# Attention in a fused block: the first group in two halves of queries, and value products in seven bursts a group for ten

**Trace summary.** The page is one execution under the profiler, slowest core; times in us unless marked ns, Lnnn a source line. Parts: engine busy times, 40 slices in busy tenths (PEclk is TensorE's granted clock), DMA queues, the critical chain, the costliest instruction groups (busy, mean ns, idle before and its releaser), DMA issues.

```text
span 3139.5 us, 57282 instructions
## 1 busy us (share of the span) xinstructions
PE 2999.9 (96%) x18244; PEld 1635.6 (52%) x18244; DVE 2555.7 (81%) x8322; ACT 2172.3 (69%) x4801; POOL 1566.8 (50%) x2190
## 2 busy tenths in 40 slices
PE   5899999999999999999999999999999999999987
PEld 4534555555555555555555555555555555555434
DVE  3788888888888888888888888888888888888862
ACT  3377677777777777777777777777777777777664
POOL 5444554555454554545555454455555555454322
PEclk8899999999999999999999999999999999999997
DMA  4253442532433343342433443343343443333321
GB/s 113 43 83 66 81 90 59 99 82 67 90 79 82 80 86 77 76 93 63 93 86 69 87 79 84 75 96 71 71 99 61 87 90 74 85 76 78 76 50 35
DMA packets 201573, 245.54 MB, mean 78 GB/s; under 512 B 68153, under 2 KB 102457, under 8 KB 201273
## 3 DMA queue, kind: packets, MB, share of 16 engines
q1 hardware_dynamic: 201273, 241.89, 37.6%
HBM read 53.48 MB, written 51.38 MB: 33 GB/s over the span
## 4 chain that ended last, share of the span: by engine, by line
PE 68%; DVE 13%; POOL 6%; issue 6%; ACT 5%; DMA 1%; SPq 1%; POOLq 0%; DVEq 0%; ACTq 0%
PE ps_y L631 14%; PE ps_s L604 14%; PE ps_m L611 11%; PE ps_d L679 6%; DVE ps_m L824 6%; PE ps_d L682 6%; PE ps_d L685 6%; PE ps_d L691 4%; PE ps_d L672 3%; ACT pt_sb L721 3%; PE ps_d L695 2%; PE ps_d L638 2%; DVE dif_sb L854 2%; DVE ka_sb L848 2%; POOL pt_sb L941 1%
## 5 line engine op out<-in xcount | busy, mean ns | idle before, releaser
L721 ACT ACTIVATE pt_sb<-ps_s 128x512 f32<-128x512 f32 (+3 forms) x3072 | 1469.2, 493 | 844.3 <-PE ps_s L604 833.0
L824 DVE CUSTOM_DVE_ANT_0 ps_m<-ps_m,mask_sb 128x512 f32<-128x512 f32 (+3 forms) x3072 | 1682.3, 568 | 410.8 <-PE ps_m L611 380.7
L604 PE MATMUL ps_s<-qr_sb,kr_sb 99*128 99x512 bf16 (+3 forms) x3072 | 1007.3, 331 | 39.0 <-ACT pt_sb L721 29.2
L611 PE MATMUL ps_m<-kr_sb,qr_sb 96*128 96x512 bf16 (+3 forms) x3072 | 997.8, 328 | 35.4 <-DVE mx_sb L824 32.1
L941 POOL TENSOR_SCALAR_AFFINE_SELECT pt_sb<-pt_sb 128x512 f32<-128x512 f32 x512 | 329.8, 644 | 838.3 <-ACT pt_sb L721 837.7
L631 PE MATMUL ps_y<-pt_sb,v_sb 128*32 128x512 f32 (+3 forms) x6144 | 631.8, 499 | 1.2 <-POOL pt_sb L941 1.2
L604 PEld LDWEIGHTS ps_s<-qr_sb,kr_sb 99*128 99x128 bf16 x3072 | 294.5, 96 | 643.8 <-ACT pt_sb L721 317.5
L611 PEld LDWEIGHTS ps_m<-kr_sb,qr_sb 96*128 96x128 bf16 x3072 | 301.9, 98 | 299.4 <-DVE mx_sb L824 84.6
L824 DVE DVE_READ_ACCUMULATOR2_ANT mx_sb<- 128x1 f32 x3072 | 427.8, 139 | 0.0
L679 PE MATMUL ps_d<-ka_sb,wk_sb 128*128 128x256 f32 x1024 | 305.3, 395 | 3.5 <-DVE ka_sb L848 3.4
L682 PE MATMUL ps_d<-wr_sb,dif_sb 128*128 128x256 f32 x1024 | 304.4, 385 | 0.3 <-ACT ka_sb L749 0.3
(11 more groups left out here) (77 smaller groups left out, 3302.3 us busy)
## 6 DMA issues: line engine op xcount, KB each, us to landing
kr_sb<-part_sb SPq DMA_DIRECT2D x384, 128.0 KB, 4.4
qr_sb<-part_sb SPq DMA_DIRECT2D x384, 128.0 KB, 4.7
y_way<-yt_sb SPq DMA_DIRECT2D x128, 256.0 KB, 2.7
sw_sb<-qb_sb SPq DMA_DIRECT2D x496, 64.0 KB, 2.0
x_sb<-x SPq DMA_DIRECT2D x64, 256.0 KB, 2.8
yn_sb<-y_way SPq DMA_DIRECT2D x64, 256.0 KB
den_sb<-r_way SPq DMA_DIRECT2D x64, 256.0 KB
out<-x_sb SPq DMA_DIRECT2D x64, 256.0 KB, 2.2
```

What stands on the lines that cost most here:

```text
L604: eng.matmul(ps_s[:, slot % NS, 0:width], kr_sb[0:KR + NP, n % RS, j, kb * P:(kb + 1) * P], qr_sb[0:KR + NP, n % RS, j, q0:q0 + width], st ...
L611: eng.matmul(ps_m[:, u % NM, 0:width], qr_sb[0:KR, n % RS, j, i * P:(i + 1) * P], kr_sb[0:KR, n % RS, j, piece * QC:piece * QC + width], s ...
L721: eng.activation(pt_sb[:, tick % PT, j, 0:width], ps_s[:, slot % NS, 0:width], ACT.Exp, scale=SCALE).then_inc(exped, 1)
L824: eng.tensor_tensor_reduce(ps_m[:, u % NM, 0:width], ps_m[:, u % NM, 0:width], mask_sb[:, m0:m0 + width], 1.0, -3e38, ALU.add, ALU.max, mx ...
```

**Old kernel.**

| | before |
|---|---|
| median of 3 runs | 3143.84 us |
| the profiled execution, its own time | 3140.99 us |
| its span | 3139.5 us |
| PE (TensorE) busy | 2999.9 us, 96% |
| DVE (VectorE) busy | 2555.7 us, 81% |
| ACT (ScalarE) busy | 2172.3 us, 69% |
| POOL (GpSimd) busy | 1566.8 us, 50% |
| share of PE in the chain that ended last | 68% |
| PE in 40 slices of the span, in tenths | 5899999999999999999999999999999999999987 |

**Task.**

```python
def ffn(x):   # DIM = 256
    x_prev = jnp.concatenate([jnp.zeros((B, 1, C), x.dtype), x[:, :-1, :]], axis=1)
    xr = mu_r * x + (1.0 - mu_r) * x_prev
    xk = mu_k * x + (1.0 - mu_k) * x_prev
    r = jax.nn.sigmoid(xr @ W_r)
    return r * (jnp.square(jax.nn.relu(xk @ W_k)) @ W_v)

def attn(x):  # H = 16, HS = 16, T = 1024
    q, k, v = split((x @ W_qkv + b_qkv).reshape(b, t, H, 3 * HS).transpose(0, 2, 1, 3))
    q, k = _apply_rope(q, cos, sin), _apply_rope(k, cos, sin)
    att = jnp.einsum('bhqd,bhkd->bhqk', q, k) / sqrt(16)
    att = jax.nn.softmax(jnp.where(causal, att, -1e9), axis=-1)
    y = jnp.einsum('bhqk,bhkd->bhqd', att, v).transpose(0, 2, 1, 3).reshape(b, t, c)
    return y @ W_proj + b_proj

x = x + 0.5 * ffn(_layernorm(x))
x = x + attn(_layernorm(x))
x = x + 0.5 * ffn(_layernorm(x))
```

**Patch.** Two things are changed together.

The order of the start. The 16 units of maxima that the first four query tiles of group 0 need come first, from slot -53; their rows are copied by transfers of their own (`part`), which wait for two chunks of batch 0 and not for four, and their negated maxima go to the score matmuls by a path of their own (`h_fin`, `h_T`, `h_copy`, `h_rows`). The 16 scores of the first half (ticks 0 to 3) then stand at slots -25 to -10, and those of ticks 4 to 11 at slots 16 to 47 as before; no scores stand at slots 0 to 15. The other 32 units of group 0 stand at -33 to -2, and the 48 of group 1 at -1 to 34, in 36 slots. The start has 120 slots before slot 0 for 160. The first half of batch 0 goes ahead of its second half, and the feed-forward part and the projections of batch 1 start later (slot -8 for -60). The loads of batch 2 are issued inside the slots.

The bursts. The ticks 4 to 9 go two by two, so a group has seven bursts for ten. A tick of 128 queries shares the buffer of the tick of 256 ahead of it, so that three buffers suffice. A burst stands three slots after the scores of its last tick, as before.

```diff
-BURST_OF = {2, 10}
+BURSTS = [(0,), (1,), (2, 3), (4, 5), (6, 7), (8, 9), (10, 11)]
+PLACES = [(k, 0) if TICKS[k][1] != KQ * TICKS[k][0] + KQ - 1 else (k - 1, QC // 2) for k in range(NTK)]
+OWNERS = [k for k in range(NTK) if PLACES[k][0] == k]
...
-FIRST = -160
+NH = KQ * G
+UNITS_FIRST = [(i, j, piece) for i in (3, 0, 2, 1, 7, 4, 6, 5) for j in range(G) for piece in range(i // KQ + 1)]
+FIRST = -120
+HALF_MAX = -53
+REST_MAX = -33
+HALF_SCORE = -25
+
+
+def unit_slot(u):
+
+    if u < NH:
+        return HALF_MAX + u
+    if u < NU:
+        return REST_MAX + u - NH
+    if u < 2 * NU:
+        first = REST_MAX + NU - NH
+        return first + (u - NU) * (MAX_FROM + 2 * NU - first) // NU
+    return MAX_FROM + u
+
+
+def score_slot(s):
+
+    return HALF_SCORE + s if s < NH else s
...
         if b == 0:
-            return FIRST + 5 * c
+            return FIRST + 5 * c + 12 * (c // 2)
         if b == 1:
-            return -60 + 20 * c
+            return -8 + 16 * c
...
                     if b == 0:
-                        t = -50 + 18 * c if pair else FIRST + 32 + 6 * c
+                        t = -28 + 12 * c if pair else FIRST + 16 + 6 * c + 10 * (c // 2)
...
+            if n == 0:
+                s("DVE", "h_fin", n, 0.8, HALF_MAX + NH)
+                s("PE", "h_T", n, 0.5, HALF_MAX + NH, ("h_fin", n, 3))
+                s("ACT", "h_copy", n, 0.3, HALF_MAX + NH, ("h_T", n, 1))
+                s("SP", "h_rows", n, 1, HALF_MAX + NH, ("h_copy", n, 1))
...
+        def place_of(tick):
+
+            n, k = divmod(tick, NTK)
+            owner, column = PLACES[k]
+            u = n * len(OWNERS) + OWNERS.index(owner)
+            n, k = divmod(u - PT, len(OWNERS))
+            last = OWNERS[k + 1] if k + 1 < len(OWNERS) else NTK
+            return u % PT, column, n * NTK + last
...
+        for n in range(n_groups):
+            for burst in BURSTS[:-1] if n == n_groups - 1 else BURSTS:
+                ticks = [n * NTK + k for k in burst]
+                PV_SLOT[score_slot(ticks[-1] * G) + G + PV_AT] = ticks
...
+                        for dst, n, t in ((kr_sb, 1, BY_PART_K[k]), (qr_sb, 0, BY_PART_Q[k])):
+                            eng.dma_start(dst[t * HS:(t + 1) * HS, 0, :, 0:QC], part_sb[0:64, part, 0, n, 0:QC]).then_inc(half_in, 16)
...
                         pv_j = eng.matmul(ps_y[32 * j:32 * j + 32, QC - width:QC], v_sb[:, b % 2, kb, col:col + 32],
-                                          pt_sb[:, tick % PT, j, 0:width], start=(kb == 0), stop=(kb == KQ * (qc + 1) - 1))
+                                          pt_sb[:, buffer, j, column:column + width], start=(kb == 0), stop=(kb == KQ * (qc + 1) - 1))
                 pv_j.then_inc(pved, len(ticks))
...
-                tick = slot // G - 1
-                if slot % G == PV_AT and 0 <= tick < n_ticks - 1 and tick % NTK not in BURST_OF:
-                    pv((tick - 1, tick) if tick % NTK - 1 in BURST_OF else (tick,))
+                if slot in PV_SLOT:
+                    pv(PV_SLOT[slot])
...
                 act.wait_ge(scored, slot + 1)
-                act.wait_ge(pved, tick - PT + 1)
-                eng.activation(pt_sb[:, tick % PT, j, 0:width], ps_s[:, slot % NS, 0:width], ACT.Exp, scale=SCALE).then_inc(exped, 1)
+                buffer, column, done = place_of(tick)
+                act.wait_ge(pved, done)
+                eng.activation(pt_sb[:, buffer, j, column:column + width], ps_s[:, slot % NS, 0:width], ACT.Exp, scale=SCALE).then_inc(exped, 1)
```

More of the change, by code:

```diff
@@ L79, in step @@
     def step(self, engine, name, i, cost, start, *after):
-        turn = 0 if name[0] in "my" else 1 if name[:4] == "rows" else 2
+        turn = 0 if name[0] in "myh" else 1 if name[:4] in ("rows", "part") else 2
         early = start - self.EARLY if turn == 2 else start
@@ L133, in describe @@
                 i = b * NCH + c
-                t = FIRST + 24 + 6 * c if b == 0 else (b - 1) * BSLOTS - 10 + 18 * c
+                t = FIRST + 12 + 6 * c + 10 * (c // 2) if b == 0 else (b - 1) * BSLOTS - 10 + 18 * c
+                t_v = t + 100 if b else HALF_MAX - 14 + 3 * c
                 s("DVE", "a_st0", i, 0.33, t, ("f_xadd", self.ffn_at[b, c, 0], 2), ("a_st1", i - 1, 0))
@@ L141, in describe @@
                 s("ACT", "a_xn", i, 0.48, t, ("a_T", i, 1), ("a_V", i - NCH, 1), ("r_QK", (b - 1) * 2 * NCH + NCH + c, 1))
-                s("PE", "a_V", i, 4, t + 100, ("a_xn", i, 2))
-                s("ACT", "a_vc", i, 0.5, t + 100, ("a_V", i, 1))
+                s("PE", "a_V", i, 4, t_v, ("a_xn", i, 2))
+                s("ACT", "a_vc", i, 0.5, t_v, ("a_V", i, 1))
                 s("POOL", "a_bias", i, 1.2, t + 40, ("a_x1", i, 1), ("b_add", 0, 1))
@@ L167, in describe @@
                 part = ("r_hi", "r_mid", "r_low")[TERMS_Q[BY_PART_Q[t]]]
-                s("SP", f"rows{t}", n, 1.6, max(FIRST, at - 2 * GSLOTS + 1 + 3 * t), (part, last, 2),
+                if n == 0:
+                    s("SP", f"part{t}", n, 1, FIRST + t, (part, NCH // 2 - 1, 2), (f"part{t - 1}", n if t else -1, 0))
+                s("SP", f"rows{t}", n, 1.6, max(FIRST, at - 2 * GSLOTS + (20 if n == 1 else 1) + 3 * t), (part, last, 2),
                   (f"rows{t - 1}", n if t else -1, 0))
[L170 to L173, removed]
+            if n == 0:
+                s("DVE", "h_fin", n, 0.8, HALF_MAX + NH)
+                s("PE", "h_T", n, 0.5, HALF_MAX + NH, ("h_fin", n, 3))
+                s("ACT", "h_copy", n, 0.3, HALF_MAX + NH, ("h_T", n, 1))
+                s("SP", "h_rows", n, 1, HALF_MAX + NH, ("h_copy", n, 1))
+            maxima = at - LEAD if n else NH - LEAD
+            s("DVE", "m_fin", n, 0.9, maxima + 1)
+            s("PE", "m_T", n, 0.5, maxima + 4, ("m_fin", n, 4))
+            s("ACT", "m_copy", n, 0.3, maxima + 4, ("m_T", n, 1))
+            s("SP", "m_rows", n, 1, maxima + 4, ("m_copy", n, 1))
             for qc in range(NQC):
@@ L194, in describe @@
         s("DVE", "b_add", 0, 0.5, 1, ("b_P", 0, 1))
-        for i in range(min(nb, XR) * NCH):
+        for i in range(2 * NCH):
             self.slots["load", i] = FIRST - 20
-            self.steps.pop(("load", i), None)
+        for i in range(2 * NCH, min(nb, XR) * NCH):
+            s("SP", "load", i, 1, 4 * (i - 2 * NCH))
     READER = {"f_T": "f_xn", "f_K": "f_relu", "f_R": "f_tanh", "f_V": "f_u", "a_T": "a_xn", "r_QK": "r_b0",
-              "a_V": "a_vc", "p_P": "xp", "m_T": "m_copy", "b_P": "b_add"}
+              "a_V": "a_vc", "p_P": "xp", "m_T": "m_copy", "h_T": "h_copy", "b_P": "b_add"}
     def can_make(self, name, i, slot):
@@ L205, in can_make @@
         _, _, _, early_too, after_too = self.steps[self.READER[name], i]
-        later = slot + (8 if slot < MAX_FROM else 3)
+        later = slot + (8 if slot < REST_MAX else 3)
         return early <= slot and early_too <= slot + 4 and self.ready(slot, after) and self.ready(
@@ L219, in apart @@
             return math.ceil(lag * 0.4)
-        return math.ceil(lag * 0.5) if slot < MAX_FROM else lag
+        return math.ceil(lag * 0.5) if slot < HALF_MAX else lag
     def place(self):
@@ L237, in place @@
             for e in self.RATE:
-                boost = 2.5 if slot < MAX_FROM or slot >= self.nb * BSLOTS else 1.7 if slot < 0 else 1.0
+                boost = 2.5 if slot < HALF_MAX or slot >= self.nb * BSLOTS else 1.7 if slot < NH else 1.0
                 credit[e] = min(credit[e] + self.RATE[e] * boost, self.AHEAD[e] * boost)
@@ L244, in place @@
                     if e == "PE" and free:
-                        first = [n for n in ("m_T", "f_T", "a_T") if chains[e][n] and self.can_make(n, chains[e][n][-1], slot)]
+                        first = [n for n in ("m_T", "h_T", "f_T", "a_T") if chains[e][n] and self.can_make(n, chains[e][n][-1], slot)]
                         if first:
@@ L301, in place @@
         for n in range(self.nb * NG):
-            assert self.slots[f"rows{NT - 1}", n] + 6 <= n * GSLOTS + MAX_FROM, ("rows", n)
-            assert self.slots["m_rows", n] + 3 <= n * GSLOTS, ("m_rows", n)
+            assert self.slots[f"rows{NT - 1}", n] + 6 <= unit_slot(n * NU + (0 if n else NH)), ("rows", n)
+            assert self.slots["m_rows", n] + 3 <= score_slot(n * GSLOTS + (0 if n else NH)), ("m_rows", n)
+        assert self.slots[f"part{NT - 1}", 0] + 4 <= HALF_MAX, "part"
+        assert self.slots["h_rows", 0] + 3 <= HALF_SCORE, "h_rows"
+        for c in range(NCH):
+            assert self.slots["a_vc", c] < (score_slot(G) if c < NCH // 2 else NH + G), ("a_vc", c)
         for k in range(self.nb * NG * NQC):
@@ L369, in macaron @@
         mt_sb = sb("mt_sb", [P, 2, P], BF16)
+        hp_sb = sb("hp_sb", [P, G, NP, KQ], BF16)
+        hres_sb = sb("hres_sb", [P, NH])
         wr_sb = sb("wr_sb", [P, CC, C])
@@ L446, in swapped_of @@
         def swapped_of(i):
-            return pt_sb[:, 0, i, :].rearrange("p (k n) -> p k n", n=CH) if i < NCH else sw_sb[:, :, :]
+            if i < NCH:
```

(112 more changed lines are left out.)

2 lines of the change are left out of this document (added).

**Effect.** The kernel needs nearly the same time, 0.3% less.

The changed kernel takes 3133.45 us (median of 10 runs, 3126.83 to 3139.44); before, 3143.93 us (median of 10, 3138.24 to 3145.08). The ratio is 0.997 with a 95% interval of 0.9962 to 0.9978. It is faster, by 10.5 us where 54 were forecast, and outside the range of 3066 to 3118 us.

A forecast was written before the change was run, and what follows sets the result against it. The prediction took PE, busy 96% of the span in the steady part, as the bound: 3143.8 less 38 us for the bursts and 16 us for the start gives about 3090 us, range 3066 to 3118 us.

The forecast's parts named there:

- The cost of a burst: Value products on PE: each burst costs 0.24 us once, beyond about 0.85 us for streaming 512 columns, whatever its ticks.
- That PE's saving is the kernel's saving: Steady part: PE, busy 96% against DVE's 81%, is the bound, so shortening PE's own stream shortens the time.
- the 46 us: Bursts on PE: three fewer in each of 64 groups, 192 x 0.24 us; 8 off for waits on DVE, 38 kept.
- The exponentials lose nothing: Longer bursts: exponentials lose no time, as the score they need stands behind the burst on PE anyway; no size given.
- The way to the other side: DVE starves in 192 long bursts, holding PE up some 0.35 us each; start gains nothing: about 3165 us; slower 0.04.
- The start: Before the steady part: earlier rows and scores fill PE's idle holes, 16 us gained of 35 idle.

**Why the prediction was wrong.**

The forecast was 3090 us, 38 us from the bursts and 16 from the start; measured are 3133.45 us against 3143.93, a gain of 10.5 us. A burst here is the value products of one tick (a block of 128 keys, four slots); a slot has one score matmul with its exponential on ACT, one matmul for a maximum with its reduction on DVE, and in most slots a piece of dense work; a pair is two ticks in one burst. The main cause: the pairs shortened PE's own stream as computed, and PE lost nearly all of it again in other places of the same batch, where it now had to wait for ACT's exponentials and copies. Over ten steady batches, in which 120 bursts fewer should have saved 28.8 us, PE's idle time rose by 19.6 us; of its waits those that ACT ended rose from 15.7 to 31.4 us, while those that DVE ended stayed (12.1 and 11.7 us). The other 9 us went in PE's busy time, as its matmuls overlapped less; that short waits did this is inferred. The period of a batch stayed at 187.6 us (187.63 before, 187.62 after). With the pairs alone, on the old start, the kernel took 3139.02 us against 3142.95, 3.9 us for 192 bursts fewer, where 38 were forecast.

**The cost of a burst, right.** It was said that a burst costs PE 0.24 us beyond its columns and that a pair would take 1.95 us for 2.18. In the changed kernel a pair of full ticks takes 1.86 us to the next score and 0.09 us ahead of it, 1.95 us. The page "TensorEngine Tiling (Array Packing)" of the Trainium skill says, under Key Properties, that changing the tiling mode drains TensorE. Each burst goes into a mode of 32 columns and out again, and the trace is in line with that, with 0.24 us per burst and nothing per tick inside it. No run here shows that the drain is what costs the 0.24 us.

**That PE's saving is the kernel's saving, wrong.** This is the step that failed: "what shortens PE's own stream shortens the time", with only 8 of the 46 us taken off for waits; some 42 were lost. It was argued from averages, PE 96% busy and DVE 81%, and ACT, at 69%, was not weighed. But some slots of each batch hold no dense work; there a score and a maximum take PE about 0.44 us, while ACT needs about 0.5 us from a full exponential to its next instruction and has copies of the dense work in between (three of them within 1.7 us at the place told next). A single burst in such a stretch gave ACT 1.09 us to catch up. Put together with the next one, it comes four slots later: PE first waits (0.39 and 0.77 us at one such place), and then runs both bursts while ACT's queue runs dry (it idles 1.99 us there, where it idled 1.13 us behind the single burst). There the pair cost 0.86 us where it should have saved 0.24. Two runs show that it is the place that decides: with pairs only where the trace had shown a gain, six in a batch of twelve, the kernel took 3121.91 us against 3144.38; with only the other six it took 3170.45 us. In the first of these kernels, in the batch followed group by group, three, one and two pairs saved 0.73, 0.24 and 0.48 us, 0.24 us each, as the sum had said. A third comparison shows that the work beside PE is the cause: with exponentials and maxima cut to 128 columns the pairs gave 26.3 us (3069.70 to 3043.35 us) where they gave 3.9 us in full. That run cut the work of both engines; it is the traces that name ACT: with the pairs alone the waits for exponentials rose over the whole kernel from 29.2 to 47.2 us and those for ACT's copies from nothing to 6.9 us, and those for DVE went from 32.1 to 31.7 us. That the lighter kernels do not give the full 46 us is explained in part by waits for DVE, which rose from 12.1 to 17.3 us over ten batches in which 12.5 us of the saving were missing; at the one place that was followed DVE itself waited for the rotary transfer. The near equality of the saving and the loss comes of places that gain and places that lose, and is no fixed period of a batch, since other choices of places moved the period to 186.41 and 189.41 us.

**"The exponentials lose nothing", wrong.** It is true that no exponential waits for its buffer, as the score that it needs stands behind the burst. But they lose the time in which they caught up: in the whole kernel the waits for exponentials rose from 29.2 to 42.3 us. The way to the other side that was named, DVE starved in long bursts and PE held up by 0.35 us behind each, had the right kind of loss and the wrong engine. PE's waits for DVE did rise in the changed kernel, from 32.1 to 40.7 us, but that came with the new start (40.9 us with it alone) and not with the long bursts (31.7 us with the pairs alone).

**The start, right in direction, 4 us for 16.** With the new start alone the kernel took 3138.70 us against 3142.95. The scores of the second half of the first group begin 13.3 us earlier (145.1 us for 158.4), but by then PE had done 286 dense matmuls for 357; they are done on a full PE after that, and the fifth group begins 3.4 us earlier (308.1 us for 311.5). The reordering also moved waits: with the new start alone those of the transposes for ACT fell from 50.4 to 31.0 us, and those of the maxima for DVE rose from 32.1 to 40.9 us. The lead that was left seems to hang on PE's clock too. Up to that first score the windows of the kernel after, and then of the new start alone, are (busy time of PE, PEld, DVE, ACT and POOL, granted clock, DMA):

```profile
0.00:145.10 145.10, 102.26 (x406) 69.25 (x407) 79.25 (x246) 53.43 (x105) 74.66 (x112) 0.84 0.37 86
```

```profile
0.00:145.10 145.10, 103.02 (x444) 69.87 (x448) 86.09 (x270) 59.39 (x118) 78.66 (x119) 0.91 0.43 92
```

In the same time the second got 444 matmuls done for 406, at a mean clock of 0.91 for 0.84 of full speed; its fifth group began at 300.2 us. Both have the same order of the start, and the pairs hardly act there (with them alone the fifth group begins at 311.2 us for 311.5), so most of these 8 us are probably the spread between executions of one schedule; with one trace of each kernel this is not shown. The Trainium skill, in "TensorE: Matmul & The Clock Gate", What's actually happening, says that the slow clock, 1.2 GHz, is the default and that activity releases it. The trace agrees: in the kernel after the mean was 0.74 between 67 and 145.1 us, where PE was busy 56.15 of 78.1 us, and 1.00 between 400 and 800 us, where it was busy 389.70 of 400. The busy time alone does not fix the mean: with the new start alone the same 78.1 us had 0.85 at 56.92 us busy.

**What to carry to other kernels.**

A matmul burst between waits of other engines is not only work, it can be the time in which they catch up; before two bursts are joined, look in the trace at each place for whether PE is the engine that the others wait for there, and join them only where it is. An average of 96% busy says nothing about the places where PE is not the limit. Follow one marker (here the first score of each group) through both traces: the difference shows place by place what is gained and what is given back.

**What the runs showed of the hardware that was not expected.**

- Joining two bursts of column-tiled matmuls saves 0.24 us where nothing else waits: with six pairs in the free places 0.73, 0.24 and 0.48 us in the groups with three, one and two pairs of the batch shown, and with the lighter exponentials and maxima 0.61 to 0.73 us for three pairs in three of the four groups of each of ten batches.
- PE's idle time did not show all that was lost: with the six pairs in the other places ten batches grew by 17.8 us although 14.4 us of bursts were saved, and PE's idle time grew by 19.2 us; the other 13 us are in its busy time.
- The spread of the executions grew with the new start (16 us over ten executions with it alone, 8 us over 19 before), and goes with the mean granted clock: of ten executions with the start alone the two at 0.990 and 0.991 took 3128.88 and 3126.57 us, and the eight at 0.983 to 0.988 took 3134.88 to 3142.62 us. That the clock differs in the start is seen in two traces only, of two kernels with the same order of the start (0.91 and 0.84 up to 145.1 us).
